# Another order of the attention's stages on all five queues of a decoder layer

### What does this kernel compute?

```python
x = layernorm(x + attn(x, Wqkv_w, Wqkv_b, out_w, out_b))   # 16 heads of 16, one k and v, causal softmax
x = layernorm(x + xattn(x, ctx_512, ctx_512))              # 32 query heads of 8, 8 key/value heads, softmax
x = layernorm(x + ffn(x, ...))                             # sum over top-2 of 8 experts + base_y
```

### What was edited?

The five lists are replaced; stages, operations and buffers stay as they are. A common shift of all distances of one list means nothing by itself: what counts is the order of the stages and their distances to each other within a list. The rings follow the new order.

```diff
 PE_ORDER = [
-    ("s_proj", 0, 1), ("c_max", 2, 0), ("s_main", 0, 2), ("s_turn", 0, 3), ("c_max", 3, 0), ("s_res", 0, 1), ("s_main", 1, 2),
-    ("c_shift", 0, 0), ("s_max", 0, 3), ("c_sum", 1, -1), ("c_main", 0, 0), ("c_out", 0, -1), ("s_sum", 0, 2), ("c_main", 1, 0),
-    ("s_max", 1, 3), ("c_turn", 0, 1), ("s_qkv", 0, 4), ("c_main", 2, 0), ("s_shift", 0, 3), ("c_max", 0, 1), ("x2_logit", 0, -3),
-    ("s_out", 0, 2), ("c_main", 3, 0), ("x2_turn", 0, -2), ("c_max", 1, 1), ("c_sum", 0, 0),
+    ("s_max", 1, 2), ("x2_logit", 0, -4), ("c_turn", 0, 0), ("c_main", 2, -1), ("s_out", 0, 1), ("x2_turn", 0, -3),
+    ("c_max", 0, 0), ("s_shift", 0, 2), ("c_max", 1, 0), ("s_proj", 0, 1), ("c_main", 3, -1), ("c_sum", 0, -1),
+    ("c_max", 2, 0), ("c_max", 3, 0), ("s_turn", 0, 3), ("c_sum", 1, -1), ("s_res", 0, 1), ("s_main", 0, 2),
+    ("c_shift", 0, 0), ("s_main", 1, 2), ("c_out", 0, -1), ("s_max", 0, 3), ("c_main", 0, 0), ("s_qkv", 0, 4),
+    ("s_sum", 0, 2), ("c_main", 1, 0),
 ]
 ACT_ORDER = [
-    ("s_proj", 0, 1), ("x2_read", 0, -3), ("s_split", 0, 4), ("s_exp", 0, 2), ("s_turn", 0, 3), ("c_log", 0, -2),
-    ("c_rsqrt", 0, -2), ("w_high", 1, 1), ("s_log", 0, 1), ("s_rsqrt", 0, 1), ("s_exp", 1, 2), ("c_read", 0, -1),
-    ("c_values", 0, 1), ("c_exp", 0, 0), ("c_rows", 0, 1), ("s_read", 0, 2), ("c_exp", 1, 0), ("c_turn", 0, 1), ("c_exp", 2, 0),
-    ("w_high", 0, 2), ("c_keys", 0, 2), ("c_exp", 3, 0), ("s_rows", 0, 4), ("x2_logit", 0, -3),
+    ("s_turn", 0, 4), ("c_rsqrt", 0, -1), ("w_high", 0, 1), ("c_values", 0, 2), ("c_read", 0, 0), ("s_exp", 0, 3),
+    ("s_log", 0, 2), ("s_rsqrt", 0, 2), ("s_exp", 1, 3), ("w_high", 1, 1), ("c_exp", 0, 1), ("c_rows", 0, 2),
+    ("s_rows", 0, 5), ("c_exp", 1, 1), ("s_read", 0, 3), ("x2_logit", 0, -2), ("c_turn", 0, 2), ("c_exp", 2, 1),
+    ("s_split", 0, 6), ("s_proj", 0, 3), ("c_exp", 3, 1), ("x2_read", 0, -1), ("c_keys", 0, 4), ("c_log", 0, 0),
 ]
 DVE_ORDER = [
-    ("w_low", 2, 0), ("s_den", 0, 1), ("s_out", 0, 1), ("c_max", 1, 0), ("s_rows", 0, 3), ("s_proj", 0, 1), ("c_max", 2, 0),
-    ("c_stats", 0, -2), ("c_keys", 0, 1), ("c_aggr", 0, -2), ("c_max", 3, 0), ("s_res", 0, 1), ("s_turn", 0, 3), ("s_stats", 0, 1),
-    ("c_newton", 0, -2), ("s_aggr", 0, 1), ("c_shift", 0, 0), ("s_newton", 0, 1), ("c_newton", 1, -2), ("s_newton", 1, 1),
-    ("c_newton", 2, -2), ("s_newton", 2, 1), ("s_max", 0, 3), ("s_ln", 0, 1), ("c_ln", 0, -2), ("c_den", 0, -1), ("w_low", 0, 1),
-    ("c_out", 0, -1), ("c_rows", 0, 1), ("w_low", 1, 1), ("s_max", 1, 3), ("c_res", 0, -1), ("s_bias", 0, 4), ("s_shift", 0, 3),
-    ("c_max", 0, 1),
+    ("c_ln", 0, -3), ("c_res", 0, -2), ("s_max", 1, 2), ("c_stats", 0, -2), ("s_rows", 0, 3), ("s_den", 0, 1),
+    ("c_aggr", 0, -2), ("s_out", 0, 1), ("c_max", 0, 0), ("c_max", 1, 0), ("w_low", 1, -1), ("s_shift", 0, 2),
+    ("s_proj", 0, 1), ("c_max", 2, 0), ("c_max", 3, 0), ("s_res", 0, 1), ("c_newton", 0, -2), ("s_stats", 0, 1),
+    ("s_turn", 0, 3), ("c_newton", 1, -2), ("s_aggr", 0, 1), ("c_shift", 0, 0), ("w_low", 2, -1), ("s_newton", 0, 1),
+    ("c_keys", 0, 2), ("s_newton", 1, 1), ("c_den", 0, -1), ("s_newton", 2, 1), ("s_max", 0, 3), ("s_ln", 0, 1),
+    ("c_newton", 2, -2), ("s_bias", 0, 4), ("w_low", 0, 0), ("c_out", 0, -1), ("c_rows", 0, 1),
 ]
 POOL_ORDER = [
-    ("base_split", 0, 0), ("c_keys", 0, -3), ("x_bias", 0, -1), ("s_split", 0, 1),
+    ("c_keys", 0, -3), ("base_split", 0, 0), ("x_bias", 0, -3), ("s_split", 0, 1),
 ]
 SP_ORDER = [
-    ("load_xT", 0, 4), ("load_ctx", 0, 2), ("load_base", 0, 2), ("load_x", 0, 2), ("store_w", 0, 0), ("load_w", 0, 3),
-    ("store_x2", 0, -2),
+    ("store_w", 0, -5), ("load_ctx", 0, -1), ("load_w", 0, -2), ("store_x2", 0, -5), ("load_x", 0, 0), ("load_xT", 0, 3),
+    ("load_base", 0, 0),
 ]
```

### Where does the old version spend its time?

How to read it: one execution, slowest core, us unless ns; L and a number is a source line. 1 busy time by engine, 2 the same in 40 slices (tenths; PEclk the granted TensorE clock), 3 DMA queues, 4 the chain that set the end, 5 groups by cost and what they waited for, 6 DMA issues and landing times. The chain is left out here.

```text
span 696.4 us, 10895 instructions
## 1 busy us (share of the span) xinstructions
PE 580.7 (83%) x3224; PEld 415.8 (60%) x3251; DVE 446.6 (64%) x988; ACT 314.9 (45%) x673; POOL 142.6 (20%) x159
## 2 busy tenths in 40 slices
PE   2767877976798778889876698999999999999982
PEld 2444544554555455555433476888878787887872
DVE  4688677966887779879884583344433443344396
ACT  2447566664766566768753311223223222323214
POOL 2511111011011110111110002134334333432100
PEclk9999898988989899999998699999999999999997
DMA  8113444124413442244432690015446544111523
GB/s 266 37 63 107 149 160 167 62 105 168 151 41 143 167 166 99 88 148 160 166 116 90 210 354 30 9 53 170 167 168 223 187 145 174 42 55 30 168 74 121
DMA packets 54438, 90.44 MB, mean 130 GB/s; under 512 B 6284, under 2 KB 25231, under 8 KB 54384
## 3 DMA queue, kind: packets, MB, share of 16 engines
q1 hardware_dynamic: 50640, 80.43, 33.2%
q0 software_dynamic: 3744, 9.31, 4.2%
HBM read 56.18 MB, written 34.47 MB: 130 GB/s over the span
## 5 line engine op out<-in xcount | busy, mean ns | idle before, releaser
L485 ACT ACTIVATE prob<-scores 128x1024 f32<-128x1024 f32 x96 | 97.9, 1020 | 16.3 <-PE scores L938 11.4
L1174 ACT ACTIVATE silu<-inner 128x512 f32<-128x512 f32 x55 | 32.9, 598 | 152.1 <-PE inner L1556 110.6
L1334 DVE TENSOR_TENSOR hT<-hiddenT,hT 128x512 fp32r<-128x512 f32 x39 | 27.0, 691 | 87.9 <-ACT hT L1180 87.9
L631 DVE TENSOR_REDUCE max_c<-scores 128x8 f32<-128x1024 f32 x64 | 77.6, 1212 | 5.6 <-PE scores L928 5.2
L1551 PE MATMUL inner<-weights,sT_hi 128*128 x156 | 68.7, 440 | 0.5 <-issue 0.3
L1140 POOL DMA_INDIRECT chosen_y<-lane_hot,to_row x39 | 40.0, 1026 | 133.1 <-DVE lane_hot L1349 133.1
L419 POOL TENSOR_TENSOR x_bias<-x_in,b_o 128x256 f32<-128x256 f32 x16 | 11.6, 726 | 257.6 <-DMA x_in<-in_x 257.6
L1552 PE MATMUL inner<-weights,sT_hi 128*128 x156 | 61.5, 394 | 0.0
L928 PE MATMUL scores<-k_c,q_c 96*128 96x512 f32 x128 | 45.3, 435 | 17.2 <-DVE max_c L631 17.2
L1134 POOL DMA_INDIRECT rows<-x,from_row x39 | 38.2, 979 | 83.6 <-DVE from_row L1316 72.0
L938 PE MATMUL scores<-q_c,k_c 128*128 128x512 f32 x128 | 46.0, 441 | 6.3 <-ACT prob L485 5.7
(11 more groups left out here) (218 smaller groups left out, 1392.5 us busy)
## 6 DMA issues: line engine op xcount, KB each, us to landing
split_w<-halves SPq DMA_DIRECT2D x32, 768.0 KB, 5.7
weights<-split_w SPq DMA_DIRECT2D x8, 3072.0 KB, 13.7
raw_w<-in_expert_w SPq DMA_DIRECT2D x16, 768.0 KB, 4.6
weights<-chosen_y SPq DMA_DIRECT2D x8, 512.0 KB, 8.5
xT_in<-in_xT SPq DMA_DIRECT2D x16, 128.0 KB, 4.6
x_in<-in_x SPq DMA_DIRECT2D x16, 128.0 KB, 3.6
x<-stream SPq DMA_DIRECT2D x16, 128.0 KB, 4.5
ctxT_in<-in_ctxT SPq DMA_DIRECT2D x16, 96.0 KB, 4.0
```

What stands on the lines that cost most here:

```text
L485: act.activation(prob[:, m, :], scores[:, n, :], ACT.Exp, scale=scale).then_inc(sem[exped], 1)
L631: dve.tensor_reduce(out_[:, 8 * unit:8 * unit + 8], scores[:, n, :].rearrange("p (h k) -> p h k", k=S), AX.X, ALU.max).then_inc(sem[read], 1)
```

### What were the times without the change?

| | us |
|---|---|
| time, median of 3 runs (lowest, highest) | 703.19 (698.84, 703.6) |
| the profiled execution: span of its profile | 696.4 |
| PE busy | 580.7 (83%) |
| DVE busy | 446.6 (64%) |
| ACT busy | 314.9 (45%) |
| POOL busy | 142.6 (20%) |

### What happened to the run time?

Faster: a run takes 5.4% less time than it did.

The changed kernel takes 662.31 us (median of 4 runs, 659.79 to 663.35) beside 701.3 us of the kernel before in the same comparison (4 runs): 39 us less, a ratio of 0.9462 with a 95% interval of 0.9413 to 0.9511. The profiled execution has a span of 660.5 us, before 696.4 us. Medians in this document are over all runs of a kernel, while ratios and their intervals use its fast runs alone, those within 1.5% of its fastest.

What follows compares the result with a forecast made beforehand. The prediction took a late load, not an engine at its peak, to bound the attention. It subtracted three quarters of the projection's waits, 703.2 - 36.9 x 0.75 = 675.5 us, and predicted 675 us, range 660 to 692.

Steps and rivals of the forecast that it cites:

- A load that comes too late bounds the attention, and the new queue order removes it: Attention: the late xT_in load stalls ScalarE 3.22 us a step, then projection and residual addition; load_xT eight rows ahead removes it.
- The load is then issued over one step, some 20 us, before ScalarE needs it: Sync queue: load_xT goes from four to eight rows ahead of store_w, issued some 20 us before ScalarE needs it.
- No step can fall below VectorE's work, 18.3 us: Attention step: VectorE, busy 33.72 of 40 us, needs 18.3 of 21.75 us; 15 steps give at most about 50 us.
- The gain is the projection's 36.9 us of waits less a quarter for new waits, 27.7 us: Output projection on TensorE: its 14 waits, 36.9 us, should go; counted at 0.75, giving 675.5 us from 703.2.
- The quarter: Discount on the projection's 36.9 us for new waits of the tighter order, as VectorE's wait for a projection behind s_turn and c_sum.
- Fill, drain and experts keep their lengths: Outside the full attention steps: the fill, the drain and the experts were claimed to keep their lengths.
- The loads of x and of the context could stall in the new queue, for 730 us: Sync queue: load_ctx or load_x stalls behind store_x2, 4.5 us in each of 14 steps; slower by over 1%: 0.06.

### Why was the prediction right, and where its size was off?

The main cause of the gain is the place of one load on the sync queue. Before, the load of xT (the transposed input of a row) left 0.87 us behind a weight load that waits for VectorE, and ScalarE stood 41.8 us in 12 waits until it had landed. The loss went on to the output projection on TensorE, which stood 36.9 us in 14 waits, and from there to VectorE. In the kernel before, moving that load alone by one row took the time from 695.9 to 657.43 us (ratio 0.9455; the full change 0.9462), and in the new kernel, issuing it late again brought 696.82 us (ratio 0.9968).

- *A load that comes too late bounds the attention, and the new queue order removes it.* Right, as both of those runs show.
- *The load is then issued over one step, some 20 us, before ScalarE needs it.* Right: 20.7 us for the last row; before, ScalarE was free for its copy 1.4 us after the issue.
- *No step can fall below VectorE's work, 18.3 us.* It held for the new kernel: its step is 19.0 us, of which VectorE works 167.73 / 9 = 18.6. As a bound it was a little high, as it was read from 40 us and one step: over nine steps VectorE's work in the kernel before was 162.32 / 9 = 18.0 us. In the new kernel with one of VectorE's three subtractions for the weight split (w_low) moved away from a collision with GpSimd the work was 158.96 / 9 = 17.7, the mean step 18.45 and one step 17.8 us (250.24 to 268.01).
- *The gain is the projection's 36.9 us of waits less a quarter for new waits, 27.7 us.* This is the term that was mis-sized: the gain is 39 us by the medians and 35.9 by the two profiles. The quarter had no row behind it. New waits did arise, but on ScalarE, which has time to spare (18.6 us in 9 waits for ctx_in from 100 to 340 us); VectorE, which sets the step, was idle for 3.4 us in nine steps. The projection that now stands behind s_turn and c_sum cost it 1.3 us in two waits from 100 to 340 us. The wait itself was a good measure: in the nine full steps before, ScalarE waited 32.2 us for the load, the projection 29.3 and VectorE's residual addition 30.6, and these steps shrank by 31.3 us (by 34.1 with only the load moved). VectorE's idle time in them, 40.1 us, was a ceiling: it fell by 36.7 us, and VectorE's own work grew by 5.4, with 27.2 us instead of 17.9 in the w_low subtractions, some of which now collide with GpSimd (below).
- *Fill, drain and experts keep their lengths.* Not quite: the fill gave 4.7 us, the last six rows 5.0, and the part behind the attention took 5.1 us more in the profiled execution (310.2 us before, 315.3 after, 310.9 with only the load moved in the old order). Why that part is longer stays open. The attention alone gained 41.0 us; that the 35.9 us of the profiles lie so near the 36.9 us of the waits is in part luck, as the longer part behind it took 5.1 us back.
- *The loads of x and of the context could stall in the new queue, for 730 us.* They cost the step little: for the context ScalarE waits the 18.6 us named above, and VectorE was idle for 3.4 us in nine steps. GpSimd's wait for x_in, 205.5 us from 100 to 380 us in the kernel before, looked like a loss of its own, but with only the xT load moved it stayed (167.5 us from 100 to 330 us), and the gain was whole all the same.
- The prediction had no term for TensorE's clock. Over nine steps the granted clock was 0.89 before, 0.99 after, and 1.00 with only the load moved; TensorE's busy time for the same stages fell from 164.6 to 155.1 and 151.8 us. The waits cost twice: TensorE stands, and the matmuls behind the wait run slower. In the step shown, TensorE had stood for 2.89 us before the projection, and the granted clock was then 0.50 (258 to 260 us), the lower of its two levels; the projection's six matmuls took from 258.22 to 259.83 us, 1.61 us, and in the new kernel, at a clock of 1.00, from 224.26 to 225.20, 0.94 us. The Trainium skill, "TensorE: Matmul & The Clock Gate", Part 1, describes the array's clock as 1.2 GHz after idling and 2.4 GHz when busy; the trace agrees, with 0.50 behind the wait and 1.00 once TensorE had worked again, so that 0.89 is a mean over both levels. How much of the 3.5 us that a full step gained is the wait and how much the clock, no run here separates over all steps.

### What carries over to other kernels?

A queue that issues in order delays every transfer behind a wait, whatever that transfer needs itself (here the load that left 0.87 us behind the waiting weight load): compare the issue of each load with the moment at which its user is free for it, and move the one with no room before touching the compute order. When several engines wait in turn, find the first wait that ends in a transfer. Count it once, on any one of them (29 to 32 us in nine steps here, for 31.3 and 34.1 gained), and take the idle time of the engine that will bind next (40.1 us) as the ceiling; a discount for new waits needs a row of its own. A change of five lists may rest on one entry: run that entry alone before keeping the rest.

### What did the runs show of the hardware beside this?

VectorE's subtraction for w_low took 1.54 us instead of 0.69 where it ran beside GpSimd's two multiplies for k_c, and the two multiplies took 2.49 us instead of 2.04. VectorE and GpSimd in the kernel after:

```profile
219.29 1.54 DVE L758 TENSOR_TENSOR halves<-raw_w,halves 128x512 fp32r<-128x512 f32 x1
...
219.24 2.49 POOL L429 TENSOR_TENSOR k_c<-k_split,cst 96x512 fp32r<-96x512 f32 x2 [0.98 <-PE scores L939]
```

With that part of w_low moved four stages later in VectorE's list, out of the way, the longest of the 48 parts fell from 2.537 to 0.693 us, and the multiplies beside which VectorE now runs s_shift are back at 2.04 us:

```profile
218.56 1.22 DVE L645 TENSOR_TENSOR q_s<-misc,cst 32x1024 fp32r<-32x1024 f32 x1
...
218.40 2.04 POOL L429 TENSOR_TENSOR k_c<-k_split,cst 96x512 fp32r<-96x512 f32 x2 [0.97 <-PE scores L939]
```

w_low reads two tensors from SBUF, s_shift one from PSUM and one from SBUF. The Trainium skill, "SBUF — State Buffer", section "Who interferes with whom", states that a VectorE instruction with two SBUF inputs contends with a GpSimd instruction that reads SBUF, and one with at most one, outside the 2-port modes, does not; both pairs here agree, 1.54 against 0.69 us for w_low, and for s_shift beside the multiplies 1.22 us, as long as the same instruction of c_shift, which ran at 225.85 us without a multiply beside it. In the new order this collision cost the engine that sets the step 8.7 us in nine steps: its w_low parts were busy for 27.2 us there, and for 18.5 with the one part moved.
